# Odd line groups of a criss-cross attention kernel moved to partitions 32 to 127

## The chip, the cores and the metric

The kernel runs on one core of one Trainium2 chip. A core has TensorE (PE, with weight loads shown apart as PEld), VectorE (DVE), ScalarE (ACT), GpSimd (POOL) and SyncE (SP, which here only issues DMAs); SBUF has 128 partitions, and 16 DMA engines move data between it and DRAM. The metric is device time in microseconds, the median of several executions.

## The reference, cut to what matters

```python
# x: 8 images of 512 channels, 96 x 96 pixels, float32; C // 8 = 64 channels for q and k
q, k, v = (einsum('nchw,oc->nohw', x, w) + b for w, b in ((wq, bq), (wk, bk), (wv, bv)))
e_row = einsum('ncyx,ncyi->niyx', q, k)              # along the row of each pixel
e_col = einsum('ncyx,ncix->niyx', q, k)              # along its column, the pixel itself masked
attn  = softmax(concatenate([e_row, masked e_col], axis=1), axis=1)
a_row, a_col = attn[:, :96], attn[:, 96:]
out = einsum('niyx,ncyi->ncyx', a_row, v) + einsum('niyx,ncix->ncyx', a_col, v)
x = gamma * out + x
# then a whitening over all images: per group of 16 channels the mean and the 16 x 16
# covariance of x, its shrunk Cholesky factor L, and out = inverse(L) (x - mean)
```

## The kernel before

The eight images are worked on one after another; the whitening's last pass follows them. One image has these stages, in the order in which TensorE runs them:

1. The q and k projection (line 1012), 24 tiles of 384 pixels loaded by line 330.
2. The v stage, 36 tiles of 256 pixels (`for t in range(NT)`). `project_v` (line 981) computes v, ACT (line 519) and DVE (line 722) split it into a high and a low float16 half, and line 525 stores it to the DRAM tensor `v_dram` (512 bytes for one pixel and 128 channels: both halves). Beside it run the energies, the exponentials and the sums; then the attention is scaled on POOL (`stage`, line 465, into `pbuf`), turned by TensorE (`turn_attention`, line 1004, a transpose against the identity), and split into float16 halves by ACT (`turned_high`, line 535) and DVE (`turned_low`, line 783), back into the tensor `att`. After this, one line of the attention (96 positions i by 96 positions of the output) has i on partitions 0 to 95.
3. The aggregation. The work unit is a line group: 8 rows (or 8 columns) of the image for one block of 128 channels. There are 4 channel blocks `cc` with 12 groups of rows (a = 0 to 11) and 12 of columns (a = 12 to 23) each, 96 in all. Eighteen of the row groups (`EARLY`) are done inside the v stage (`aggregate_early`, line 1036); the other 78 (`GROUPS_LEFT`, index k) follow it. For each, SP loads v of the group from `v_dram` (`load_v`, line 383): 96 partitions (position along the line), 8 lines, 512 bytes each. In a row group these are 768 pieces of 512 bytes in DRAM, in a column group the 8 lines of a partition lie together, 4096 bytes. TensorE multiplies (`aggregate`, line 1071): 8 lines with 3 products of halves each, 24 matmuls with v as the weights and a contraction over 96 partitions, into one of two PSUM pairs, and DVE adds the result to the accumulator in `qk` (`accumulate`, line 779).
4. The turning of the result and the products for the covariance (lines 1081, 1091, 1093, with ACT line 651 and DVE line 880), woven between the groups: for channel block 0 from k = 19 on, for block 1 from k = 31 on, for block 2 from k = 55 on, and for block 3 after the last group. ACT stores the result to `y_dram` (line 645). The residual x of blocks 2 and 3 is loaded (line 348, issued by SP in one order with the v loads) and gets its bias on ACT (line 542) before the row groups of its block.

The 78 loads of v go to six slots in turn (`VS` = 6, `vin[k % 6]`): the two halves of `xt`, of `xs` and of `vbuf`, buffers of the v stage. A load with k of 6 or more waits until TensorE has finished the group that used its slot (line 375). The first six wait for the v stage: k = 0 and 1 for GpSimd's last use of `xt`, k = 2 and 3 for TensorE's last use of `xs`, and k = 4 and 5 for the last store of v to land (lines 379 to 381). The early groups use two slots, a view of `ytr` and `vearly`. The tensor `pbuf` has two uses: the staging of the attention in the v stage, and the third slot of turned results (`ytr_slots[2]`) in the aggregation.

All orders are written out by hand. Engines and queues run theirs in program order; a wait holds everything behind it on that engine.

Of the kernel before, what the change touches and what calls it, by code (L numbers as in the profile page):

```python
# [8 lines left out]
def criss_cross_whitening_kernel(nc, x, wq_t, bq, wk_t, bk, wv_t, bv, gamma, out):  # L9
# [9 lines left out]
    P = 128  # L19
# [28 lines left out]

    PAIR_A = NT
    EARLY = {25: ((0, 0), (0, 1)), 26: ((0, 2), (0, 3)), 27: ((0, 4), (0, 5)), 28: ((0, 6), (0, 7)), 29: ((0, 8),),  # L50
             30: ((1, 0), (1, 1)), 31: ((1, 2), (1, 3)), 32: ((1, 4), (1, 5)), 33: ((0, 9), (1, 6)), 34: ((1, 7),)}
    EARLY_GROUPS = [group for t in sorted(EARLY) for group in EARLY[t]]
    NE = len(EARLY_GROUPS)
    GROUPS_LEFT = [(1, 8), (1, 9), (0, 10), (1, 10), (0, 11), (1, 11)]
    GROUPS_LEFT += [(cc, a) for cc in range(2) for a in range(NG, 2 * NG)]
    GROUPS_LEFT += [(cc, a) for cc in range(2, KC) for a in range(2 * NG)]
    NA = len(GROUPS_LEFT)
    DONE = [max(k for k, (c, a) in enumerate(GROUPS_LEFT) if c == cc) + 1 for cc in range(KC)]
    assert sorted(EARLY_GROUPS + GROUPS_LEFT) == [(cc, a) for cc in range(KC) for a in range(2 * NG)]
    PAIR_USES = PAIR_A + NA  # L60
    PAIR_READY = NA
    LINES = 2 * NG
# [51 lines left out]
    with ctx:  # L114
# [3 lines left out]
        def sem(name):  # L118
# [16 lines left out]
        vearly = ctx.enter_context(nc.sbuf_tensor("vearly", [P, R * 2 * P], F16))  # L135
        vin_early = [ytr[:, :, :, 0:2 * P].rearrange("p u s c -> p (u s) c"), vearly[:, :].rearrange("p (r c) -> p r c", r=R)]

        pbuf = sb("pbuf", [P, 2 * RT * H])
        pstage = pbuf[0:H, :].rearrange("p (v r i) -> p v r i", v=2, r=RT)
        ytr_slots = [ytr[:, 0, :, :], ytr[:, 1, :, :],  # L140
                     pbuf[:, :].bitcast(F16)[:, 0:SB * GC].rearrange("p (s c) -> p s c", s=SB)]
        xmax = sb("xmax", [P, NQ])
# [35 lines left out]

        att_lines = att[0:H, :, :].rearrange("p o (l i) -> p (o l) i", i=H)

        att_parts = att[0:H, :, :].bitcast(F16).rearrange("p o (l h i) -> p (o l) h i", h=2, i=H)
        att4 = att[0:H, :, :].rearrange("p o (l i) -> p o l i", i=H)
        acc4 = qk[:, :, :].rearrange("p u (y x) -> p u y x", x=W)
        max_r, sum_r, max_c, sum_c, joint, fac_ct, fac_r, fac_c = (stat[0:H, i, :] for i in range(8))
# [63 lines left out]
        exp_done = sem("exp_done")  # L248
        masked = sem("masked")
        sums_done = sem("sums_done")  # L250
        stat_t = sem("stat_t")
        shift_done = sem("shift_done")
        shift_exp = sem("shift_exp")
# [59 lines left out]
        def _(sp):  # L313
# [9 lines left out]
            for n in range(0, N):  # L323
# [32 lines left out]
                def load_early(j):  # L356
                    cc, g = EARLY_GROUPS[j]
                    if j >= 2:
                        sp.wait_ge(early_ready, n * NE + (j - 1))
                    wait_rows_stored(g)  # L360
                    sp.dma_start(vin_early[j % 2][0:H, :, :], v_rows[n, cc, :, g * R:(g + 1) * R, :]).then_inc(early_loaded[j % 2], 16)

                for t in range(X_AHEAD, NT):
                    sp.wait_ge(xs_lo, n * UNITS + (t - 1) * SUB)
# [6 lines left out]
                def load_v(k):  # L371
                    cc, a = GROUPS_LEFT[k]
                    o, g = divmod(a, NG)
                    if k >= VS:
                        sp.wait_ge(pair_ready, n * PAIR_READY + (k - VS + 1))
                    elif k == 2:
                        sp.wait_ge(unit_read, n * UNITS + (UNITS + 4))
                        wait_rows_stored(g)
                    elif k == 4:
                        for u in range(2):  # L380
                            sp.wait_ge(v_stored[u], n * (8 * NT) + (8 * NT + 16))
                    lines = (v_rows, v_cols)[o][n, cc, :, g * R:(g + 1) * R, :]
                    sp.dma_start(vin[k % VS][0:H, :, :], lines).then_inc(v_loaded[k % VS], 16)

                sp.wait_ge(xs_lo, n * UNITS + UNITS)
                for u in range(2):
# [49 lines left out]
        def _(pool):  # L436
            pool.memset(ident[:, :], 1.0).then_inc(consts_made, 1)
            pool.memset(gram_sb[:, :, :], 0.0).then_inc(consts_made, 1)
            pool.memset(ones_sq, 1.0).then_inc(consts_made, 1)
            pool.memset(ones_row[:, :], 1.0).then_inc(consts_made, 1)  # L440
            pool.memset(off_diag[:, :], 1.0).then_inc(consts_made, 1)
# [6 lines left out]
            for n in range(0, N):  # L448
                def low_part(t, q):
                    pool.wait_ge(xs_hi, n * UNITS + t * SUB + (q + 1))  # L450
                    pool.tensor_tensor(xs[:, q, 1, :, :], xt[:, t % 2, :, q::SUB], xs[:, q, 0, :, :].bitcast(F32),  # L451
                                       ALU.subtract).then_inc(xs_lo, 1)

                def mask(g):
                    pool.wait_ge(exp_done, n * LINES + (NG + g + 1))
                    cols = att4[:, 1, g * R:(g + 1) * R, :]
                    pool.tensor_tensor(cols, cols, off_diag[:, :].unsqueeze(1).broadcast_to([H, R, H]), ALU.mult).then_inc(masked, 1)

                def stage(i):
                    if i < 2:  # L460
                        pool.wait_ge(factors, n * 2 + 2)
                    else:
                        pool.wait_ge(bank_ready, n * BANK_USES + (i - 1 + 2))
                    l = i * RT
                    pool.tensor_tensor(pstage[:, i % 2, :, :], att_lines[:, l:l + RT, :],
                                       factor[:, l:l + RT].unsqueeze(2).broadcast_to([H, RT, H]),
                                       ALU.mult).then_inc(staged, 1)

                for q in range(SUB):
                    low_part(0, q)  # L470
                for t in range(NT):
                    e, late = first_group(t), first_group(t - 1)
                    i = (t - T_FIRST) * TPT
                    if late is not None and late >= NG:
                        mask(late + 1 - NG)
                    if t + 1 < NT:
                        low_part(t + 1, 0)
                    for v in (2, 3):
                        if 0 <= i and i + v < NTR:
                            stage(i + v)  # L480
                    if e is not None and e >= NG:
                        mask(e - NG)
                    if t + 1 < NT:
                        low_part(t + 1, 1)
                    if t == F_TILE:
                        stage(0)
                        stage(1)
                    for v in (4, 5):
                        if 0 <= i and i + v < NTR:
                            stage(i + v)  # L490

        @block.scalar
        def _(act):
# [13 lines left out]
            for n in range(0, N):  # L507
# [24 lines left out]

                def turned_high(i):
                    act.wait_ge(bank_ready, n * BANK_USES + (i + 3))
                    nc.scalar.activation(att_parts[:, i * RT:(i + 1) * RT, 0, :],  # L535
                                         bank[0:H, i % 2, 0:RT * H].rearrange("p (r i) -> p r i", i=H),
                                         ACT.Copy, scale=ATT_UP).then_inc(bank_high, 1)

                def add_bias(cc, p):
# [150 lines left out]
        def _(dve):  # L690
# [26 lines left out]
            for n in range(0, N):  # L717
# [62 lines left out]

                def turned_low(i):
                    dve.wait_ge(bank_high, n * BANK_USES + (i + 1))
                    nc.vector.scalar_tensor_tensor(  # L783
                        att_parts[:, i * RT:(i + 1) * RT, 1, :], bank[0:H, i % 2, 0:RT * H].rearrange("p (r i) -> p r i", i=H), ATT_UP,
                        att_parts[:, i * RT:(i + 1) * RT, 0, :], ALU.mult, ALU.subtract).then_inc(bank_free, 1)

                def small(k, ins, base):
                    ins.then_inc(chain, 1)
# [165 lines left out]
        def _(pe):  # L954
# [18 lines left out]
            for n in range(0, N):  # L973
# [24 lines left out]
                    last.then_inc(lines_ready, 1)  # L998

                def turn_attention(i):  # L1000
                    pe.wait_ge(staged, n * NTR + (i + 1))
                    pe.wait_ge(bank_free, n * BANK_USES + (i + 1))
                    for r in range(RT):
                        last = nc.tensor.transpose(bank[0:H, i % 2, r * H:(r + 1) * H], pstage[:, i % 2, r, :], ident[0:H, 0:H])
                    last.then_inc(bank_ready, 1)

                def project_qk(t, u, load):
# [21 lines left out]
                def aggregate_early(j):  # L1029
# [3 lines left out]
                    pe.wait_ge(early_free, n * NE + (j + 1))  # L1033
                    for r in range(R):
                        for i, (vh, ah) in enumerate(((1, 0), (0, 1), (0, 0))):
                            last = nc.tensor.matmul(early_lines[:, r, :], vin_early[j % 2][0:H, r, vh * P:(vh + 1) * P],  # L1036
                                                    att_parts[:, g * R + r, ah, :], start=i == 0, stop=i == 2)
                    last.then_inc(early_ready, 1)

                for t in range(NT):  # L1040
# [21 lines left out]
                def aggregate(k):  # L1062
                    cc, a = GROUPS_LEFT[k]
                    v = k % VS
                    if k == 0:
                        pe.wait_ge(bank_free, n * BANK_USES + (BANK_G + 2))
                    pe.wait_ge(v_loaded[v], n * (NA // VS * 16) + (k // VS + 1) * 16)
                    pe.wait_ge(pair_free, n * PAIR_USES + (PAIR_A + k + 1))
                    for r in range(R):
                        for i, (vh, ah) in enumerate(((1, 0), (0, 1), (0, 0))):  # L1070
                            last = nc.tensor.matmul(agg_lines[k % 2][:, r, :],  # L1071
                                                    vin[v][0:H, r, vh * P:(vh + 1) * P],
                                                    att_parts[:, a * R + r, ah, :], start=i == 0, stop=i == 2)
                    last.then_inc(pair_ready, 1)

                def turn(cc, b):
# [82 lines left out]
```

## Time and profile before

| | |
|---|---|
| median of 3 runs | 5257.96 us (5248.59 to 5264.03) |
| the profiled execution | 5262.5 us |
| its span, first to last instruction | 5260.6 us |
| busy: PE, PEld, DVE, ACT, POOL | 4621.8, 3688.1, 3166.1, 2227.4, 1333.7 us |
| mean granted TensorE clock | 0.956 of full speed |
| moved by DMA | 1395.94 MB, 265 GB/s over the span |

```profile
PE   8997999899988998899979998899879998677776
PEclk9998999899998999899989998999989998899999
DMA  7679858995789677976799579967897679599999
GB/s 226 198 221 288 281 173 252 271 316 174 241 241 304 209 227 229 293 258 188 226 289 293 165 249 263 299 196 236 237 266 250 209 221 293 217 425 428 428 427 407
```

The lines cut the span into 40 slices of 131.5 us. A digit is a share in tenths: how busy TensorE was, the granted TensorE clock, the mean busy share of the 16 DMA engines; the last line is what these moved. An image takes a little over four slices. The last five slices are the final pass over all images.

### The profile page before, as it was taken

Reading aid. Unit: us, or ns where it says so; the run is one execution under the profiler, and the core shown is the slowest. Engines: PE = TensorE matmul, PEld = TensorE weight load, DVE = VectorE, ACT = ScalarE, POOL = GpSimd, SP = SyncE. Lnnn points to the kernel's source line nnn. Section 1 sums busy time; section 2 is a strip of 40 time slices with the busy share of each in tenths; the row PEclk is TensorE's granted clock in tenths of the full one; section 3 lists DMA queues with packets and bytes.
Section 4 is the critical chain, followed back from the end, with each engine's and each line's share of the span. In section 5 each row is a group of like instructions: output and inputs, shape, how many; then the busy total and the mean of one; then the engine's idle time right before and its main releaser. Section 6 shows DMA issues by size and latency. Waiting matters only on the chain.

```text
span 5260.6 us, 98161 instructions
## 1 busy us (share of the span) xinstructions
PE 4621.8 (88%) x41538; PEld 3688.1 (70%) x41538; DVE 3166.1 (60%) x3975; ACT 2227.4 (42%) x2943; POOL 1333.7 (25%) x1067
## 2 busy tenths in 40 slices
PE   8997999899988998899979998899879998677776
PEld 5777777777778677777777777777777777543333
DVE  6745784577556865577457855685557655533333
ACT  3643365235533453345533653355334543233332
POOL 1640056004610263015500560036201640000000
PEclk9998999899998999899989998999989998899999
DMA  7679858995789677976799579967897679599999
GB/s 226 198 221 288 281 173 252 271 316 174 241 241 304 209 227 229 293 258 188 226 289 293 165 249 263 299 196 236 237 266 250 209 221 293 217 425 428 428 427 407
DMA packets 862338, 1395.94 MB, mean 265 GB/s; under 512 B 42544, under 2 KB 731216, under 8 KB 830160
## 3 DMA queue, kind: packets, MB, share of 16 engines
q1 hardware_dynamic: 647536, 898.83, 57.3%
q10 hardware_dynamic: 214368, 490.83, 25.4%
q8 instruction: 332, 5.44, 0.4%
q14 instruction: 102, 0.84, 0.1%
HBM read 898.21 MB, written 453.55 MB: 257 GB/s over the span
## 4 chain that ended last, share of the span: by engine, by line
PE 55%; DMA 26%; DVE 11%; ACT 4%; issue 2%; POOL 1%; SPq 1%; ACTq 0%
PE pair L981 23%; DMA att<-y_dram 10%; PE bank L1012 9%; PE pair L1071 7%; DMA vbuf<-v_dram 5%; DMA xs<-v_dram 3%; PE misc L1091 3%; DMA xt<-v_dram 3%; PE bank L1081 2%; DMA qk<-x 2%; PE bank L1120 2%; ACT xs L512 2%; PE pair L1120 2%; PE bank L997 1%; PE misc L1036 1%
## 5 line engine op out<-in xcount | busy, mean ns | idle before, releaser
L451 POOL TENSOR_TENSOR xs<-xt,xs 128x512 fp32r<-128x512 f32 x576 | 858.7, 1492 | 2864.2 <-ACT xs L512 2863.1
L981 PE MATMUL pair<-wv_hi,xs 128*128 128x512 f32 x4608 | 1499.1, 398 | 52.9 <-POOL xs L451 37.6
L981 PEld LDWEIGHTS pair<-wv_hi,xs 128*128 128x128 f32 x4608 | 869.6, 189 | 263.4 <-POOL xs L451 38.4
L779 DVE SCALAR_TENSOR_TENSOR qk<-pair,cst,qk 128x768 f32<-128x768 f32 x624 | 634.7, 1017 | 536.9 <-PE pair L1071 536.4
L981 PE MATMUL pair<-wv_lo,xs 128*128 128x512 f32 x2304 | 902.2, 392 | 0.0
L512 ACT CAST xs<-xt 128x512 fp32r<-128x512 f32 x576 | 378.1, 658 | 863.6 <-PE pair L981 844.3
L651 ACT ACTIVATE ytr<-bank,cst 128x512 f16<-128x512 f32 x384 | 261.0, 686 | 797.2 <-PE bank L1081 414.2
L722 DVE SCALAR_TENSOR_TENSOR vbuf<-pair,cst,vbuf 128x512 f16<-128x512 f32 x576 | 404.2, 743 | 278.9 <-ACT vbuf L519 278.8
L942 DVE TENSOR_SCALAR att<-pair,cst 128x384 f32<-128x384 f32 x384 | 237.3, 618 | 459.7 <-PE pair L1120 459.7
L1012 PE MATMUL bank<-att,wqk 128*128 128x384 f32 x1536 | 500.4, 487 | 0.0
L981 PEld LDWEIGHTS pair<-wv_lo,xs 128*128 128x128 f32 x2304 | 435.6, 189 | 82.9
L783 DVE SCALAR_TENSOR_TENSOR att<-bank,att 96x384 f16<-96x384 f32 x384 | 194.4, 546 | 443.9 <-ACT att L535 443.9
L1120 PE MATMUL bank<-att,vbuf 128*128 128x384 f32 x720 | 302.9, 502 | 161.9 <-DMA att<-y_dram 161.9
L1012 PEld LDWEIGHTS bank<-att,wqk 128*128 128x128 f32 x1536 | 289.9, 190 | 199.3 <-issue 1.9
L675 ACT ACTIVATE att<-bank,cst 128x384 f32<-128x384 f32 x384 | 222.8, 580 | 476.0 <-DMA out<-att 317.3
L795 DVE TENSOR_REDUCE xmax<-att 128x1 f32<-128x1536 f32 x192 | 330.8, 1751 | 91.6 <-DMA att<-x 91.4
L1071 PE MATMUL pair<-att,vbuf 96*128 96x96 f16 x4992 | 285.5, 222 | 113.5 <-DMA vbuf<-v_dram 112.7
L542 ACT ACTIVATE qk<-qk,cst 128x1536 f32<-128x1536 f32 x192 | 297.0, 1568 | 165.0 <-DMA qk<-x 165.0
L1071 PE MATMUL pair<-att,xs 96*128 96x96 f16 x4992 | 283.5, 221 | 76.8 <-DMA xs<-v_dram 75.5
L1071 PEld LDWEIGHTS pair<-att,vbuf 96*128 96x128 f16 x4992 | 260.5, 107 | 129.0 <-DMA vbuf<-v_dram 126.3
L880 DVE SCALAR_TENSOR_TENSOR ytr<-bank,cst,ytr 128x512 f16<-128x512 f32 x384 | 283.3, 745 | 107.2 <-ACT ytr L651 107.2
L519 ACT ACTIVATE vbuf<-pair,cst 128x1024 f16<-128x1024 f32 x288 | 319.8, 1110 | 46.9 <-PE pair L981 28.4
(145 smaller groups left out, 6922.4 us busy)
## 6 DMA issues: line engine op xcount, KB each, us to landing
att<-x SPq DMA_DIRECT2D x192, 768.0 KB, 6.3
xt<-x SPq DMA_DIRECT2D x288, 512.0 KB, 4.3
v_dram<-vbuf ACTq DMA_DIRECT2D x288, 512.0 KB, 4.8
qk<-x SPq DMA_DIRECT2D x192, 768.0 KB, 9.1
y_dram<-qk ACTq DMA_DIRECT2D x192, 768.0 KB, 8.7
out<-att ACTq DMA_DIRECT2D x128, 1152.0 KB, 18.7
att<-y_dram SPq DMA_DIRECT2D x120, 1152.0 KB, 18.0
xt<-v_dram SPq DMA_DIRECT2D x208, 384.0 KB, 9.6
```

The lines of the kernel that those rows point to most:

```text
L451: pool.tensor_tensor(xs[:, q, 1, :, :], xt[:, t % 2, :, q::SUB], xs[:, q, 0, :, :].bitcast(F32), ALU.subtract).then_inc(xs_lo, 1)
L512: nc.scalar.copy(xs[:, q, 0, :, :], xt[:, t % 2, :, q::SUB]).then_inc(xs_hi, 1)
L519: nc.scalar.activation(vout[:, u, :, :, 0, :].rearrange("p k s c -> p s k c"), pair[:, u, :, :].rearrange("p s (k c) -> p s k c", c=P), AC ...
L542: nc.scalar.activation(piece, piece, ACT.Identity, bias=out_bias[:, cc:cc + 1]).then_inc(biased, 1)
L722: last = nc.vector.scalar_tensor_tensor(vout[:, u, :, q, 1, :], pair[:, u, q, :].rearrange("p (k c) -> p k c", c=P), v_up, vout[:, u, :, q ...
L779: nc.vector.scalar_tensor_tensor(dst, part, v_down, dst, ALU.mult, ALU.add).then_inc(pair_free, 1)
L795: nc.vector.tensor_reduce(xmax[:, j * QS + u:j * QS + u + 1], xq[:, u, :, :], AX.XY, ALU.max, apply_absolute_value=True).then_inc(x_seen, 1)
L880: nc.vector.scalar_tensor_tensor(ytr_slots[b % 3][:, :, P:2 * P], turn_ps[b % 3].rearrange("p (s c) -> p s c", c=P), y_up, ytr_slots[b % 3 ...
L981: last = nc.tensor.matmul(pair[:, t % 2, q, :], lhs, rhs, start=i == 0, stop=i == len(terms) - 1)
L1012: last = nc.tensor.matmul(bank[:, u % 2, 0:TQ], wqk[:, k, :], xq[:, u, k, :], start=k == 0, stop=k == KC - 1)
L1071: last = nc.tensor.matmul(agg_lines[k % 2][:, r, :], vin[v][0:H, r, vh * P:(vh + 1) * P], att_parts[:, a * R + r, ah, :], start=i == 0, st ...
L1120: nc.tensor.matmul(dst, wmat[:, cc, :], src[:, (2 * b + e) * FB:(2 * b + e + 1) * FB], start=True, stop=True).then_inc(fin_ready[e], 1)
```

## The change

Whether a line group is even or odd goes by its number a. Even groups are as before. For an odd group, v is loaded to partitions 32 to 127 and the attention is turned so that position i lies on partition 32 + i; partitions 0 to 31 of both hold zeros, and the matmul contracts over all 128 partitions. The zero rows of the attention come from the transpose itself: `pbuf` grows from 768 to 1024 columns so that each staged line has 32 zero columns ahead of its 96, and in odd groups the transpose reads all 128. GpSimd writes the zeros: in `pbuf` at the start of each image, in `vearly` once, and in the three odd slots `vin[1]`, `vin[3]`, `vin[5]` of each image after the v stage. So that a slot keeps its kind, the order of groups is changed a little: an odd group always takes an odd index. Four pairs of neighbours change places in all, and group (0, 11) comes to index 3, so that the wait for the last store of v moves from the load k = 4 to the load k = 3.

```diff
-             30: ((1, 0), (1, 1)), 31: ((1, 2), (1, 3)), 32: ((1, 4), (1, 5)), 33: ((0, 9), (1, 6)), 34: ((1, 7),)}
+             30: ((1, 1), (1, 0)), 31: ((1, 3), (1, 2)), 32: ((1, 5), (1, 4)), 33: ((0, 9), (1, 6)), 34: ((1, 7),)}
-    GROUPS_LEFT = [(1, 8), (1, 9), (0, 10), (1, 10), (0, 11), (1, 11)]
+    GROUPS_LEFT = [(1, 8), (1, 9), (0, 10), (0, 11), (1, 10), (1, 11)]
+    GAP = P - H
+    def filled(a):
+        return slice(GAP, P) if a % 2 else slice(0, H)
+    def spanned(a):
+        return slice(0, P) if a % 2 else slice(0, H)
...
-        pbuf = sb("pbuf", [P, 2 * RT * H])
+        pbuf = sb("pbuf", [P, 2 * RT * P])
+        gaps = pstage[:, :, :, 0:GAP]
...  load_early, SP
-                    sp.dma_start(vin_early[j % 2][0:H, :, :], v_rows[n, cc, :, g * R:(g + 1) * R, :])
+                    sp.dma_start(vin_early[j % 2][filled(g), :, :], v_rows[n, cc, :, g * R:(g + 1) * R, :])
...  load_v, SP
-                    elif k == 4:
+                    elif k == 3:
                         for u in range(2):
                             sp.wait_ge(v_stored[u], n * (8 * NT) + (8 * NT + 16))
-                    sp.dma_start(vin[k % VS][0:H, :, :], lines).then_inc(v_loaded[k % VS], 16)
+                    sp.dma_start(vin[k % VS][filled(a), :, :], lines).then_inc(v_loaded[k % VS], 16)
...  setup, GpSimd
+            pool.memset(vin_early[1][0:GAP, :, :], 0.0)
...  stage(i), GpSimd
-                    pool.tensor_tensor(pstage[:, i % 2, :, :], att_lines[:, l:l + RT, :],
+                    pool.tensor_tensor(pstage[:, i % 2, :, GAP:P], att_lines[:, l:l + RT, :],
...  start and end of each image, GpSimd
+                pool.wait_ge(ytr_free[2], n * (KC * NB // 3) + 1)
+                pool.memset(gaps, 0.0)
...
+                pool.wait_ge(xs_lo, n * UNITS + UNITS)
+                pool.memset(vin[1][0:GAP, :, :], 0.0).then_inc(slot_gaps, 1)
+                pool.wait_ge(unit_read, n * UNITS + (UNITS + 4))
+                pool.memset(vin[3][0:GAP, :, :], 0.0).then_inc(slot_gaps, 1)
+                pool.wait_ge(v_stored[1], n * (8 * NT) + (8 * NT + 16))
+                pool.memset(vin[5][0:GAP, :, :], 0.0).then_inc(slot_gaps, 1)
...  turned_high on ACT, turned_low on DVE alike
-                    nc.scalar.activation(att_parts[:, i * RT:(i + 1) * RT, 0, :],
-                                         bank[0:H, i % 2, 0:RT * H].rearrange("p (r i) -> p r i", i=H),
+                    side = spanned(i * RT // R)
+                    nc.scalar.activation(att_parts[side, i * RT:(i + 1) * RT, 0, :],
+                                         bank[side, i % 2, 0:RT * H].rearrange("p (r i) -> p r i", i=H),
...  turn_attention, TensorE
-                        last = nc.tensor.transpose(bank[0:H, i % 2, r * H:(r + 1) * H], pstage[:, i % 2, r, :], ident[0:H, 0:H])
+                        last = nc.tensor.transpose(bank[spanned(g), i % 2, r * H:(r + 1) * H],
+                                                   pstage[:, i % 2, r, 0 if g % 2 else GAP:P], ident[0:H, 0:H])
...  aggregate, TensorE (aggregate_early alike, without the wait)
+                    if k < VS and a % 2:
+                        pe.wait_ge(slot_gaps, n * (VS // 2) + (k // 2 + 1))
-                                                    vin[v][0:H, r, vh * P:(vh + 1) * P],
-                                                    att_parts[:, a * R + r, ah, :], start=i == 0, stop=i == 2)
+                                                    vin[v][spanned(a), r, vh * P:(vh + 1) * P],
+                                                    att_parts[spanned(a), a * R + r, ah, :], start=i == 0, stop=i == 2)
```

## Rows read from the trace of the kernel before

**Rows 1.** The chain that ended last: shares of the span by engine and line.
```profile
PE 55%; DMA 26%; DVE 11%; ACT 4%; issue 2%; POOL 1%; SPq 1%; ACTq 0%
by line: PE pair L981 23.4%; DMA att<-y_dram 9.9%; PE bank L1012 9.5%; PE pair L1071 7.2%; DMA vbuf<-v_dram 4.9%; DMA xs<-v_dram 3.4%; PE misc L1091 3.0%; DMA xt<-v_dram 2.9%; PE bank L1081 2.3%; DMA qk<-x 2.2%; issue 2.0%; PE bank L1120 1.
```

**Rows 2.** Windows: length, busy (instructions) per engine, clock, DMA share, GB/s.
```profile
371.00:410.00 39.00, 28.51 (x486) 26.17 (x485) 20.70 (x23) 1.11 (x1) 0.00 (x0) 0.82 0.97 233
410.00:443.00 33.00, 30.38 (x468) 27.43 (x467) 23.21 (x31) 14.53 (x20) 0.00 (x0) 1.00 1.04 349
443.00:568.00 125.00, 100.14 (x1576) 94.60 (x1573) 72.94 (x88) 40.16 (x47) 0.00 (x0) 0.85 1.00 274
```

**Rows 3.** Chain in order of time, first image: start, length, what.
```profile
374.32 4.54 DMA v_dram<-vbuf
378.92 3.98 DMA vbuf<-v_dram
...
390.32 8.30 DMA xt<-v_dram
398.67 1.21 PE pair L1071 x24
399.90 8.80 DMA xt<-v_dram
408.74 1.19 PE pair L1071 x24
...
442.55 15.51 DMA qk<-x
458.09 8.49 DMA y_dram<-qk
...
467.04 13.18 DMA vbuf<-v_dram
480.27 2.11 PE pair L1071 x24
```

**Rows 4.** DMA queue lines of 390 to 407 us: packets, MB, share of 16 engines.
```profile
q1 hardware_dynamic: 1173, 4.12, 102.3%
```

**Rows 5.** The same of 4650 to 4800 us, the final pass.
```profile
DMA packets 7825, 64.15 MB, mean 428 GB/s; under 512 B 867, under 2 KB 867, under 8 KB 867
```

**Rows 6.** The same of 548 to 560 us, the last column groups of image 1.
```profile
DMA packets 1042, 4.26 MB, mean 355 GB/s; under 512 B 146, under 2 KB 146, under 8 KB 1040
q1 hardware_dynamic: 724, 2.54, 65.4%
```

**Rows 7.** The same of 943.5 to 946 us, row loads alone in image 2.
```profile
q1 hardware_dynamic: 1187, 0.60, 104.5%
```

**Rows 8.** The same of 325.5 to 328.5 us, one early load alone.
```profile
q1 hardware_dynamic: 784, 0.39, 45.3%
```

**Rows 9.** The same of 443 to 568 us, channel blocks 2 and 3.
```profile
q1 hardware_dynamic: 21135, 24.59, 79.4%
qk<-x SPq DMA_DIRECT2D x7, 768.0 KB, 16.8
```

**Rows 10.** Timeline of SP, image 1: start, length, issue (times), idle before.
```profile
371.73 0.88 SPq L383 DMA_DIRECT2D xs<-v_dram  x2
378.92 0.89 SPq L383 DMA_DIRECT2D vbuf<-v_dram  x2
```

**Rows 11.** Timeline of TensorE behind them, the same columns.
```profile
376.32 4.02 PE L1071 MATMUL pair<-att,xs 96*128 96x96 f16 x48 [0.71 <-DMA xs<-v_dram]
382.95 4.02 PE L1071 MATMUL pair<-att,vbuf 96*128 96x96 f16 x48 [2.60 <-DMA vbuf<-v_dram]
```

**Rows 12.** Timeline of DVE, column groups of image 1.
```profile
390.33 2.07 DVE L779 SCALAR_TENSOR_TENSOR qk<-pair,cst,qk 128x768 f32<-128x768 f32 x2 [0.32 <-PE pair L1071]
392.71 1.02 DVE L779 SCALAR_TENSOR_TENSOR qk<-pair,cst,qk 128x768 f32<-128x768 f32 x1 [0.32 <-PE pair L1071]
394.32 1.02 DVE L779 SCALAR_TENSOR_TENSOR qk<-pair,cst,qk 128x768 f32<-128x768 f32 x1 [0.59 <-PE pair L1071]
```

**Rows 13.** Groups of weight loads and of GpSimd: shape, times, busy us, mean ns.
```profile
L1071 PEld LDWEIGHTS pair<-att,vbuf 96*128 96x128 f16 x4992 | 260.5, 107 | 129.0 <-DMA vbuf<-v_dram 126.3 <-issue 0.3
L1091 PEld LDWEIGHTS misc<-ytr 128*128 128x128 f16 x1536 | 156.8, 102 | 29.5 <-issue 7.9 <-DVE ytr L880 1.5
L438 POOL MEMSET gram_sb<- 128x1032 f32 x1 | 1.0, 962 | 0.0
```

**Rows 14.** Timeline of GpSimd at the end of the v stage, image 1.
```profile
365.35 1.31 POOL L451 TENSOR_TENSOR xs<-xt,xs 128x512 fp32r<-128x512 f32 x1
```

More of the change, by code:

```diff
@@ L59, in criss_cross_whitening_kernel @@
     assert sorted(EARLY_GROUPS + GROUPS_LEFT) == [(cc, a) for cc in range(KC) for a in range(2 * NG)]
+    assert all(j % 2 == a % 2 for groups in (EARLY_GROUPS, GROUPS_LEFT) for j, (_, a) in enumerate(groups))
+    GAP = P - H
[3 more added lines that the diff above has]
+        return slice(0, P) if a % 2 else slice(0, H)
     PAIR_USES = PAIR_A + NA
@@ L179, in criss_cross_whitening_kernel @@
         att_lines = att[0:H, :, :].rearrange("p o (l i) -> p (o l) i", i=H)
-        att_parts = att[0:H, :, :].bitcast(F16).rearrange("p o (l h i) -> p (o l) h i", h=2, i=H)
+        att_parts = att[:, :, :].bitcast(F16).rearrange("p o (l h i) -> p (o l) h i", h=2, i=H)
         att4 = att[0:H, :, :].rearrange("p o (l i) -> p o l i", i=H)
@@ L250, in criss_cross_whitening_kernel @@
         sums_done = sem("sums_done")
+        slot_gaps = sem("slot_gaps")
         stat_t = sem("stat_t")
@@ L360, in load_early @@
                     wait_rows_stored(g)
-                    sp.dma_start(vin_early[j % 2][0:H, :, :], v_rows[n, cc, :, g * R:(g + 1) * R, :]).then_inc(early_loaded[j % 2], 16)
+                    sp.dma_start(vin_early[j % 2][filled(g), :, :], v_rows[n, cc, :, g * R:(g + 1) * R, :]).then_inc(early_loaded[j % 2], 16)
                 for t in range(X_AHEAD, NT):
@@ L782, in turned_low @@
                     dve.wait_ge(bank_high, n * BANK_USES + (i + 1))
+                    side = spanned(i * RT // R)
                     nc.vector.scalar_tensor_tensor(
-                        att_parts[:, i * RT:(i + 1) * RT, 1, :], bank[0:H, i % 2, 0:RT * H].rearrange("p (r i) -> p r i", i=H), ATT_UP,
-                        att_parts[:, i * RT:(i + 1) * RT, 0, :], ALU.mult, ALU.subtract).then_inc(bank_free, 1)
+                        att_parts[side, i * RT:(i + 1) * RT, 1, :], bank[side, i % 2, 0:RT * H].rearrange("p (r i) -> p r i", i=H), ATT_UP,
+                        att_parts[side, i * RT:(i + 1) * RT, 0, :], ALU.mult, ALU.subtract).then_inc(bank_free, 1)
                 def small(k, ins, base):
@@ L1000, in turn_attention @@
                 def turn_attention(i):
+                    g = i * RT // R
                     pe.wait_ge(staged, n * NTR + (i + 1))
@@ L1035, in aggregate_early @@
                         for i, (vh, ah) in enumerate(((1, 0), (0, 1), (0, 0))):
-                            last = nc.tensor.matmul(early_lines[:, r, :], vin_early[j % 2][0:H, r, vh * P:(vh + 1) * P],
-                                                    att_parts[:, g * R + r, ah, :], start=i == 0, stop=i == 2)
+                            last = nc.tensor.matmul(early_lines[:, r, :], vin_early[j % 2][spanned(g), r, vh * P:(vh + 1) * P],
+                                                    att_parts[spanned(g), g * R + r, ah, :], start=i == 0, stop=i == 2)
                     last.then_inc(early_ready, 1)
```

## The prediction

> **What bounds the kernel now.** I read the chain that ended last first, then the stages by windows, then the DMA queues in single stretches, then single instructions. The chain is 55% TensorE and 26% DMA. Ten of these 26 points are the final pass, which the change does not touch; the loads of v into `vbuf`, `xs` and `xt` are 4.9, 3.4 and 2.9 points, and the residual load `qk<-x` is 2.2 [rows 1]. Together that is 13.4% of 5260.6 us = 705 us, or 88 us per image, in which TensorE stands still or runs behind a load. The windows say where. From 410 to 443 us TensorE is busy 30.4 of 33 us, so that stretch (turning block 0) is paced by the turning and not by loads. In 371 to 410 us it is busy 28.5 of 39, and in 443 to 568 us 100 of 125, with the DMA engines at a share of 0.97 and 1.00 and the clock at 0.82 and 0.85 [rows 2]. In both stretches the DMA engines are full, yet they move only 233 and 274 GB/s, where the final pass moves 428 [rows 5].
>
> The price of a packet says why. In 390 to 407 us only column loads of v are in flight: 1173 packets, 167 of them small ones of the completion count, so 1006 of 4 KB, at 102.3% of 16 engines for 17 us [rows 4]: 16 x 17 x 1.023 / 1006 = 277 ns each. At the final pass's 428 GB/s 4096 bytes would take 16 x 4096 / 428,000 us = 153 ns. That pass writes and reads 128 partitions, the v loads write 96. Row loads of v, 512-byte packets, behind each other cost 16 x 2.5 x 1.045 / 1187 = 35 ns [rows 7], and one such load alone costs 16 x 3 x 0.453 / 784 = 28 ns [rows 8]. Rows and columns read DRAM very differently but both come out near 242 GB/s (0.60 MB in 2.5 us, 4.12 MB in 17 us). What they share is the 96 partitions written. I read this as contention on the way into SBUF, among packets of v loads.
>
> **What the change does to it.** Consecutive loads will alternate between partitions 0 to 95 and 32 to 127, so that over two loads the outer 64 partitions get one share each and no side gets all three quarters every time. The bytes and the number of packets are the same. No row shows such a pair, so I bound the packet price. Upper end: 277 ns for columns and 35 for rows, nothing gained. Lower end: 153 and 28 ns. The nearest row is the stretch 548 to 560 us, where the same column loads run with stores (which read SBUF) taking a third of the engines: 16 x 12 x 0.654 = 125.6 us for 2.54 MB / 4096 = 620 packets, 202 ns [rows 6]. There too fewer v packets press on the same partitions at once. I take 202 ns for columns, 27% less, and for rows half of the way to the lone load, 10% less.
>
> [...]
>
> Stretch A, 371 to 410 us. From 390.32 to 408.74 us the chain is v loads, each with one group of matmuls behind it, 18.4 us [rows 3]. These are the eleven groups k = 8 to 18, 1.67 us each (two of DVE's additions start 1.61 us apart). With 27% less it is -5.0 us per image, 1.22 us each. The other engines allow that just so: with data at hand two additions follow each other in 2.07 us, and 24 matmuls take 1.19 [rows 3, 12], so I put their floor at 1.2. Eight images: -40 us.
>
> Stretch B, turning block 0: 0.
>
> Stretch C, 443 to 568 us. The chain's DMA part there is the 705 us less stretch A's 3.98 + 8.30 + 8.80 = 21.1 us per image (169 us): 536 us. It holds pieces like the residual's 15.51 and a v load's 13.18 us [rows 3], long because they stand in a full queue. How much of the queue is v? Queue q1 took 79.4% of 125 us, 99.3 us, for 24.59 MB; seven residual loads of 0.786 MB are 5.5 MB, at 428 GB/s 12.9 us; that leaves 86.4 us for 19.1 MB of v, 69% of the stretch [rows 9]. Half of these bytes are columns: 9.55 MB at the 244 GB/s of the pure stretch take 39.1 us, the rows the other 47.3. Less 27% and 10%: 10.6 + 4.7 = 15.3 of 86.4 us, 17.7%. The gain is 536 x 0.69 x 0.177 = 65 us. The 8.49 us of the store in the middle of the chain stay.
>
> The added wait. Load k = 3 used to go out with k = 2 at 371.73 us; now it waits for the last store of v, whose landing (374.32 + 4.54) releases SP at 378.92 [rows 3, 10]. Behind it on SP are k = 4 and 5, which waited for the same, so only this load is late. TensorE ran groups 2 and 3 in 376.32 to 380.34 and then stood 2.6 us for group 4 at 382.95 [rows 11]. After the change group 3 falls behind 382.95: one more group at 4.02 / 2 = 2.0 us, or one more load in the full queue at 1.6. I take 1.7 us, 14 us in all; bounds 0 (if stretch A drains faster anyway) and 4 us per image, if TensorE's second idle period also prolongs the low clock. Behind it are all later groups and DVE's additions, up to the first turning.
>
> Edits that cost nothing. Contraction over 128 rows: the 96-row weight load of line 1071 takes 107 ns on average, a 128-row one of line 1091 102 [rows 13]; the columns streamed stay 96. So the 128-column transposes too, and the ACT and DVE splits have more partitions but no more elements in any. The memsets: GpSimd writes 1032 float32 per partition in 0.96 us [rows 13]; a slot has 2048 float16 per partition, so 1 us by bytes, 1.9 by elements. It is idle after 366.66 us [rows 14]; `vin[1]` is ready by 368.6, `vin[3]`, released by what releases the loads at 371.73, by 373.6, and `vin[5]` by 378.9 + 1.9 = 380.8 [rows 10]; groups 3 and 5 start after 382.95, and group 1 after the v stage's end at about 371. Uncovered the last would cost up to 1.9 us per image. The `pbuf` gaps (256 elements) fall in GpSimd's idle time between images. The swapped early groups wait for the same residual piece in either order.
>
> Sum: -40 - 65 + 14 = -91 us, from 5262.5 to 5171.5. The profiled execution is 4.5 us over the median, so 5167; I say 5170 us, its own range 5130 to 5215.
>
> **The rivals.** *Full relief:* columns at 153 ns, rows at 28. Stretch A stops at the engines' floor, 11 x (1.67 - 1.2) = 5.2 us per image or -42; C: 0.45 x 39.1 + 0.2 x 47.3 = 27 of 86.4 us, 31%, 536 x 0.69 x 0.31 = -115. With +14: -143, about 5115. For it: 428 GB/s is reached elsewhere. [...] *Only at the seam:* each engine has six 4 KB packets of a load (96 / 16) and takes loads in order, so all engines are inside the same load nearly always, and only two of twelve packets meet the other kind: 27% / 6 = 4%. A -6, C 536 x 0.69 x 0.04 = -15, +14: -7, 5251. For it: loads of one queue drain in order; against: with six in flight, packets overlap (share over 1). [...]
>
> *Slower:* the limit is not on the SBUF side at all (both kinds read `v_dram` at a pitch of 48 KB), packets keep their price, and the late load k = 3 stays: +14 us, 5272, up to +32 (5290) with the low clock. It decides from the point where relief is under 1.7 us per image, or 2% of the v packets' time. Against: rows 6 has the same reads at 202 ns. That odd groups would fail to move their writes is excluded by the edit to the load itself.
>
> **How the numbers follow.** Forecast 0.50, full relief 0.15, seam 0.15, slower 0.20. This kernel's runs tell about 0.3%, 16 us, from no change (5242 to 5274). The forecast and full relief are faster; of the seam a third is faster, half the same; of the last case, whose +14 lies at the edge, 0.08 is the same and 0.12 slower, with 0.01 of the seam. Faster 0.70, same 0.17, slower 0.13. The range reaches down into full relief, 5090, and up to the late load with no relief, 5277.
>
> **What would show it.** Column loads alone in stretch A at about 320 GB/s and 202 ns instead of 244 and 277; DVE's additions there 1.2 to 1.3 us apart; row loads at 32 ns; stretch C about 8 us shorter with its clock above 0.85; stretch B of the same length; the issue of k = 3 at the landing of the last store, and TensorE idle about 4.5 us after group 2. It is wrong if columns stay near 244 GB/s, or if they speed up and stretch C does not shorten because the residual and the store set it.

## The result: 14 us faster, a sixth of what was forecast

The changed kernel took 5244.07 us (median of 20 runs, 5231.16 to 5254.66) against 5258.32 (20 runs, 5248.35 to 5269.26): ratio 0.9972, 95% interval 0.9964 to 0.9980. That is 10 to 19 us less. The forecast was 5170; the case "only at the seam" had 5251.

The page after, from parts 1, 2 and 4 (columns as before; line 1098 is the old 1071, 1004 the old 981):

```profile
span 5247.6 us, 98194 instructions
PE 4594.9 (88%) x41538; PEld 3649.9 (70%) x41538; DVE 3165.9 (60%) x3975; ACT 2218.8 (42%) x2943; POOL 1380.5 (26%) x1100
PEclk9998999899999999899989999999989998899999
GB/s 227 199 223 292 279 170 255 279 308 174 242 243 303 210 225 230 298 256 187 228 287 298 163 248 264 300 197 233 240 270 249 214 218 291 217 424 428 428 428 415
PE 57%; DMA 24%; DVE 10%; ACT 4%; issue 2%; POOL 2%; SPq 1%; ACTq 0%; POOLq 0%; DVEq 0%
```

Transfers lost two points of the chain to TensorE [rows 1]; the GB/s of the slices are nearly those of before. Busy times are nearly those of before: TensorE's is 27 us less at a slightly higher mean granted clock (0.964 against 0.956), ACT's 9 us less, and GpSimd's 47 us more for its memsets.

The stages, summed over the eight images, are cut at fixed instructions of DVE's timeline: its memset of the third slot of turned results, and the additions to the covariance of blocks 0, 1, 2 and 3. "A and B" runs from the first to the second of these marks, and so on. One profile of each kernel.

| us, eight images | v stage | A and B | C, first half | C, second half | last block | final pass |
|---|---|---|---|---|---|---|
| before | 2824.2 | 541.6 | 599.6 | 393.6 | 162.3 | 739.3 |
| changed | 2823.2 | 530.2 | 594.7 | 401.9 | 162.4 | 735.3 |

A and B lost 11 us where -26 were forecast (-40 for A, +14 for the wait). Not all of that need be the change: in the two experiments below whose total time does not move, A and B take 545.5 (only the wait) and 535.3 us (only the order in DRAM). C as a whole rose by 3 where -65 were forecast. The second half of C varies by such amounts without a change to it (it is 399.0 us in the experiment below that changes only the order in DRAM and 398.0 in the one that changes only the wait), so its +8 is not put down to the change.

The windows of image 1 (columns as in [rows 2]) and the queue in the stretch of pure column loads:

```profile
369.50:407.50 38.00, 26.09 (x485) 23.55 (x483) 20.66 (x22) 1.11 (x1) 3.59 (x2) 0.91 0.95 241
407.50:440.50 33.00, 30.35 (x467) 27.41 (x465) 23.01 (x30) 14.31 (x20) 0.00 (x0) 1.00 1.04 350
440.50:563.50 123.00, 97.58 (x1582) 92.14 (x1578) 73.37 (x89) 40.42 (x47) 0.00 (x0) 0.89 1.03 278
...
DMA packets 1242, 4.37 MB, mean 257 GB/s; under 512 B 181, under 2 KB 181, under 8 KB 1240
q1 hardware_dynamic: 1240, 4.34, 102.0%
```

The last two are of 388 to 405 us: 16 x 17 x 1.020 / (1240 - 181) = 262 ns per packet, where [rows 4] gave 277. In this stretch the price fell by 5%, not by 27%. The queue is as full as before, and loads come 1.54 us apart (1059 packets in 17 us) instead of 1.62.

One stretch is a weak measure of so small a step. From 15 to 31 us after DVE's memset of the third slot, only column loads of v are in flight in each of the eight images. There the price was 250 to 285 ns before, 268 on average, and 238 to 262 after, 250 on average. The kernel below that moves only a wait, and no load, gives 258 ns in the very stretch of [rows 4]

```profile
q1 hardware_dynamic: 1255, 4.40, 102.0%
```

(180 of these are small) and 270 over its eight images; another that leaves the column loads alone (only rows cut) gives 258 over eight, and a second kernel with alternation 262. So what alternation took off the column price lies between nothing and 7%.

### The profile page after: what moved, and what is told of

Same layout as the page of the kernel before. It is cut to its first block, busy times and chain, and to the rows that moved or that the text cites. A ratio compares the mean times of both kernels' runs of the same rounds, so it can differ in the third digit from the quotient of the medians.

```text
span 5247.6 us, 98194 instructions
## 1 busy us (share of the span) xinstructions
PE 4594.9 (88%) x41538; PEld 3649.9 (70%) x41538; DVE 3165.9 (60%) x3975; ACT 2218.8 (42%) x2943; POOL 1380.5 (26%) x1100
## 4 chain that ended last, share of the span: by engine, by line
PE 57%; DMA 24%; DVE 10%; ACT 4%; issue 2%; POOL 2%; SPq 1%; ACTq 0%; POOLq 0%; DVEq 0%
PE pair L1004 24%; DMA att<-y_dram 10%; PE bank L1037 9%; PE pair L1098 7%; DMA xs<-v_dram 4%; PE misc L1118 3%; DMA vbuf<-v_dram 3%; PE bank L1108 3%; DMA xt<-v_dram 3%; DMA qk<-x 2%; PE bank L1147 2%; PE bank L1020 2%; DVE qk L801 2%; PE misc L1020 2%; PE pair L1147 2%
## 5 line engine op out<-in xcount | busy, mean ns | idle before, releaser
L806 DVE SCALAR_TENSOR_TENSOR att<-bank,att 128x384 f16<-128x384 f32 (+1 forms) x384 | 194.5, 546 | 441.2 <-ACT att L557 441.2
L1098 PE MATMUL pair<-att,xs 96*128 96x96 f16 (+1 forms) x4992 | 288.0, 222 | 127.2 <-DMA xs<-v_dram 116.0
L1098 PEld LDWEIGHTS pair<-att,xs 96*128 96x128 f16 (+1 forms) x4992 | 262.0, 107 | 144.6 <-DMA xs<-v_dram 105.9
L1098 PE MATMUL pair<-att,vbuf 96*128 96x96 f16 (+1 forms) x4992 | 276.6, 219 | 84.0 <-DMA vbuf<-v_dram 83.3
```

What stands on the lines that cost most here:

```text
L1098: last = nc.tensor.matmul(agg_lines[k % 2][:, r, :], vin[v][spanned(a), r, vh * P:(vh + 1) * P], att_parts[spanned(a), a * R + r, ah, :], ...
```

## The experiments

Ratios are to the kernel before, run on the same chip, with 95% intervals. The diffs are condensed to the loads and waits in question. The price of a column packet is worked out as above, from the stretch of pure column loads in image 1 (for the kernels with a cut load, too); where it says "over eight images" it is the mean of the same stretch of each image.

### Which side of the transfer sets the price

The first theory to test was the one under the whole forecast: the 277 ns come from writing 96 partitions. Its rival was DRAM.

```diff
 column loads only
-    v_cols[n, cc, :, g * R:(g + 1) * R, :]                  # 96 pieces of 4 KB, 48 KB apart
+    v_flat[n, cc, g]                                        # the same, 4 KB apart
```

> The kernel before, with one edit: a column load reads 96 pieces of 4096 bytes that follow each other in DRAM (pitch 4 KB) instead of lying 48 KB apart; partitions 0 to 95, bytes and number of packets are the same, and the values are other ones, so the output isn't the reference's. Theory S (the price of 277 ns per packet comes from writing 96 partitions): 277 ns and 244 GB/s stay in the stretch of pure column loads, total time within 0.3% of before. Theory D (it comes from reading DRAM at that pitch): the price falls to 153 to 200 ns, 300 GB/s or more, and the total falls by 40 to 100 us.

Measured: 5259.91 us, ratio 1.0009 (0.9998 to 1.0019); 258 ns per packet, and 258 over eight images (242 to 283). That is no lower than the 258 of the kernels that leave the column loads alone, so no effect of DRAM order on the price is shown, and none on the total. The fall to 153 to 200 ns that the rival needs is excluded.

```diff
 column loads only
-    dma_start(vin[k % VS][0:H, :, :], v_cols[n, cc, :, g * R:(g + 1) * R, :])
+    dma_start(vin[k % VS],            v_rowcol[n, first:first + P, g * R:(g + 1) * R, :])   # 128 rows
```

> The kernel before, with one edit: a column load writes all 128 partitions (32 more packets of 4096 bytes, the next rows at the same pitch of 48 KB), a third more bytes; for channel block 3 it takes the last 128 rows, so the output isn't the reference's. Theory S: 128 partitions fit the 16 engines as the final pass's do, the packet price falls to 155 to 170 ns, a load takes 128 x 160 / 16 = 1.28 us of the queue instead of 96 x 277 / 16 = 1.66, rate about 400 GB/s; total 40 to 90 us less than before in spite of the bytes. Theory D: 277 ns stay, a load takes 2.2 us, the total rises by 100 to 200 us.

Measured: 5197.63 us, ratio 0.9887 (0.9872 to 0.9902), with a third more bytes. The queue from 390 to 405 us:

```profile
DMA packets 1658, 6.09 MB, mean 406 GB/s; under 512 B 178, under 2 KB 178, under 8 KB 1656
q1 hardware_dynamic: 1655, 6.05, 101.3%
```

16 x 15 x 1.013 / (1655 - 178) = 165 ns. So the same engines read the same kind of DRAM pieces at 406 GB/s when they write 128 partitions, and at 244 when they write 96. The first theory holds: the price lies on the SBUF side. This run alone would leave a doubt, since such a load also has 128 pieces for the 16 engines and not 96; the two kernels with 64 partitions below remove it, because they differ in nothing but where they write.

### Was the second step, from relief to time, right?

```diff
 column loads only
-    dma_start(vin[k % VS][0:H, :, :],   v_cols[n, cc, :, g * R:(g + 1) * R, :])
+    dma_start(vin[k % VS][0:H, 0:6, :], v_cols[n, cc, :, g * R:g * R + 6, :])
```

> The kernel before, with column loads of 6 of their 8 lines (packets of 3072 bytes, 25% fewer bytes; the matmuls use what is left in the slot for the other two, so the output isn't the reference's). It gives by force nearly the relief for columns that I forecast (27%) and so tests how relief turns into time. If my second step was right: stretch A about 5 us per image shorter and stretch C about 5 us, together 70 to 85 us less. Rival: other work takes over and only a third of it comes out, 20 to 35 us less; then the conversion was wrong as well as the size of the relief.

Measured: 5150.12 us, ratio 0.9798 (0.9784 to 0.9813), 106 us less. Relief of this size in column loads is worth even more than I had worked out. In the one profile, A and B are 36 us shorter and the first half of C 86. The conversion is not what failed.

### The wait of load k = 3

```diff
-                    elif k == 4:
+                    elif k == 3:
```

> The kernel before, load k = 3 waits for the last store of v as in the changed kernel, nothing else. My price: 1.7 us per image, 14 us in all (ratio 1.0027). Rival: the store lands earlier when only one load of 384 KB is beside it (in the changed kernel 3.1 us after its issue instead of 4.5), which gives back most: 0 to +5 us.

Measured: 5262.83 us, ratio 1.0007 (0.9995 to 1.0019), that is -3 to +10 us; 14 lie outside. SP's timeline in the kernel with nothing but this wait:

```profile
370.79 6.03 SPq L383 DMA_DIRECT2D xs<-v_dram  x2
376.87 1.35 SPq L383 DMA_DIRECT2D vbuf<-v_dram  x2
```

The line of two issues is now 6 us long: k = 2 goes out at its start, k = 3 at its end. The chain of the same kernel has the store that releases it:

```profile
373.38 3.06 DMA v_dram<-vbuf
```

It took 3.06 us where it took 4.54 before [rows 3], with one load of 384 KB less beside it. Loads 4 and 5 go out behind load 3, 3.49 us after the store's start where it was 4.60, so 1.1 us sooner. Groups 4 and 5, on TensorE's timeline,

```profile
382.61 4.02 PE L1071 MATMUL pair<-att,vbuf 96*128 96x96 f16 x48
```

start 9.2 us after the store's start, where it was 8.6 [rows 3, 11]. Of the 2.0 us of the late group 0.6 are left in this image.

```diff
 in the changed kernel
-                    elif k == 3:
+                    elif k == 4:
+                    g = 9 if k == 3 else g
```

> The changed kernel without the late load: load k = 3 takes the lines of group 9 again, whose stores have landed, and waits only for TensorE as before (group (0, 11) is left out of the result, so the output isn't the reference's). If the wait costs 14 us and alternation gives 28: ratio to before 0.9946. If the wait costs nothing: 0.997, like the changed kernel.

Measured: 5240.36 us, ratio 0.9970 (0.9956 to 0.9983), the changed kernel's 0.9972 again. The 14 us of gain do not come from the wait, and no larger gain is hidden behind it. What the new order of the groups is worth by itself was not run.

### Why alternation brings so little

If the price hangs on where a load writes, half-height loads show it best. In these three only the 64 partitions differ that column loads write.

```diff
 column loads only, v_cols[n, cc, 0:64, ...]
+    vin[k % VS][0:64]                       # p1
+    vin[k % VS][32:96]                      # p2
+    vin[k % VS][64 * (k % 2):][:64]         # p3: 0 to 63, 64 to 127, in turn
```

> The kernel before, column loads to partitions 0 to 63 only (64 packets of 4096 bytes; the matmuls use what is left in the slot for the rest, so the output isn't the reference's). [...] Theory Q (fewer than 128 partitions are slow, wherever they are): 255 to 275 ns.

> The same, with the 64 partitions 32 to 95 instead of 0 to 63; nothing else differs. [...] Theory Q: as with 0 to 63.

> The same, even k to partitions 0 to 63 and odd k to 64 to 127. It asks whether neighbouring loads that press on different halves help each other. Seam theory (all engines are in the same load most of the time): the price of p1 less 0 to 10%. Full overlap: 155 to 200 ns.

One profile and one run of each, from 388 to 398 us, in this order:

```profile
q1 hardware_dynamic: 631, 2.07, 96.7%
```
```profile
q1 hardware_dynamic: 594, 1.95, 67.1%
```
```profile
q1 hardware_dynamic: 673, 2.20, 86.9%
```

Less 125, 119 and 137 small packets these are 306, 226 and 259 ns per packet. They are not taken at the same load of the queue, though: DVE's additions come two in 2.38 us in all three, so the engines set the pace and the queue of the second and third is only 67% and 87% full. From 384 to 394 us the first and the third are both nearly full,

```profile
q1 hardware_dynamic: 635, 2.08, 98.7%
```
```profile
q1 hardware_dynamic: 709, 2.31, 97.8%
```

which less 128 and 144 small packets is 311 and 277 ns. The times were 5210.6, 5085.3 and 5145.7 us (before, beside them: 5260.3). Between partitions 0 to 63 and 32 to 95 lie 125 us with the same bytes, packets and issues. In their profiles 116 of these lie in the first half of C (567.9 and 451.7 us for eight images) and 6 in A and B. That the destination alone makes the difference is thereby shown. Theory Q, 255 to 275 ns for any DMA of fewer than 128 partitions wherever it writes, is excluded by 306 and 226. Why the places differ is open: no trace here shows which engine takes which packet or where packets meet. My own figures were estimates from the final pass's 153 ns: up to twice that for 0 to 63, 275 to 306 ns, where 306 were measured, and about that for 32 to 95, 155 to 180. The middle came out at 226 ns, well above these, even with the queue a third empty; what it still pays for is open.

And alternation? Loads that lie wholly on one half and take turns gain 11% with a full queue (311 to 277 ns; 15% in the later stretch), not half. In time they gain 65 of the 125 us. So two loads in flight do help each other in part. The rest I read as packets of a load that meet packets of the same load, which is the seam rival's idea with a larger share relieved than its 2 packets in 12; no trace shows which packets meet. Halves of 64 in turn gained 11 to 15%, and the changed kernel's loads of 96, of which 64 partitions are common to both kinds, at most 7%.

### Cutting the load instead

If packets of one load meet each other, the load has to be cut so that its pieces don't. Where the cut lies should decide. What the expectations call theory P is my estimate that a DMA to 32 to 95 costs about the final pass's 153 ns per packet and one to 0 to 31 up to twice that; no run had shown either.

```diff
+    for a0, a1 in ((0, 64), (64, H)):       # e6; e7: ((0, 32), (32, H))
+        dma_start(vin[k % VS][a0:a1, :, :], lines[a0:a1])      # row and column loads
```

> The kernel before, with each v load issued as two DMAs, one to partitions 0 to 63 and one to 64 to 95; same bytes, same packets. Theory S with a cause inside the load: all 16 engines now press on the same half at a time, the price per packet rises above 277 ns (300 to 400), total 30 to 150 us more. Theory D: the price stays, total within 0.5% (SP has 624 more issues of 0.4 us, of which it has the time).

> The kernel before, each v load issued as two DMAs, to partitions 0 to 31 and 32 to 95, with the reference's output. Against the split at 64 (275 ns per column packet) only the cut is moved. [...] So per column load 4 packets per engine at about 160 ns and 2 at up to 300, 207 ns on average or up to 230; stretch A's loads 1.25 to 1.4 us apart, total 30 to 80 us less. Rival Q (any DMA of fewer than 128 partitions pays about 275 ns, for whatever reason): 275 ns as with the split at 64, total +5 to +20 us for the added issues.

Measured: cut at 64, 5269.17 us, ratio 1.0017 (1.0001 to 1.0033), 275 ns. Cut at 32, 5175.86 us, ratio 0.9840 (0.9824 to 0.9857). The price at 64 didn't rise to 300 as expected; that the uncut load had been nearly as badly placed would explain it, but is not shown. The gain at 32 is there, but the price of column packets in the pure stretch is not what fell: 265 ns, and 258 over eight images, within reach of (4 x 226 + 2 x 306) / 6 = 253 (an estimate from the kernels with 64 partitions, with 0 to 31 priced like 0 to 63) but far from my 207 to 230, and no lower than in kernels whose column loads are uncut. No run shows the 160 and 300 ns that the 207 is added up from: 32 to 95 alone came to 226 ns, 0 to 63 to 306. So how the cut acts in a pure column stretch stays open. The rate rose where row loads and the residual share the queue. From 442 to 455 us with the cut at 32, and from 444 to 457 before:

```profile
DMA packets 4035, 3.48 MB, mean 268 GB/s; under 512 B 182, under 2 KB 3771, under 8 KB 4033
```
```profile
DMA packets 3188, 3.07 MB, mean 236 GB/s; under 512 B 95, under 2 KB 2926, under 8 KB 3187
```

The first half of C took 517.9 us for eight images, against 599.6 before and 596.6 with the cut at 64. To tell rows from columns, each was cut alone:

> The kernel before with the cut at 32 in the row loads only. Cut in all loads gave 0.984. If rows carry the gain (their queue moved 262 instead of 235 GB/s in the stretch with the residual, while columns went only from 277 to 265 ns): 0.985 to 0.989. [...]

> The same cut in the column loads only. If rows carry the gain: 0.996 to 1.001. If both alike: 0.992.

Measured: rows 5227.88 us, ratio 0.9936 (0.9923 to 0.9949); columns 5244.82, 0.9969 (0.9956 to 0.9982). Rows carry more, but neither the 0.985 to 0.989 for rows that carry the gain nor the 0.992 each for equal shares holds: the two gains sum to 0.95% and both cuts together give 1.6%. The first half of C shows the same: 572.5 us with the rows cut, 577.6 with the columns, 517.9 with both. Badly placed pieces of one kind hold up the other where they share the queue. The two kernels with 64 partitions show it directly: only their column loads differ, and the residual's median time to landing from 442 to 492 us is, for 0 to 63 and for 32 to 95,

```profile
qk<-x SPq DMA_DIRECT2D x5, 768.0 KB, 17.2
```
```profile
qk<-x SPq DMA_DIRECT2D x6, 768.0 KB, 9.1
```

Whether they raise each other's price or only stand ahead of each other in the queue, these rows don't separate.

The same cut on top of the alternation, and then 128-partition column loads as well:

```diff
 in the changed kernel
+    for a0, a1 in ((32, 96), (96, P) if a % 2 else (0, 32)):                # e8
+    # e9, e10: column loads to [0:128] where neighbouring rows exist, e9 as two DMAs of 4 lines
```

> The changed kernel with each v load issued as two DMAs: the middle, partitions 32 to 95, and the outer 32, 0 to 31 for even groups and 96 to 127 for odd ones; the reference's output. [...] Rival Q: 265 to 275 ns, total between the changed kernel and 15 us above it.

> The changed kernel with v loads cut at 32 and 96 as before, and with column loads to all 128 partitions where the rows beside the wanted ones exist (even groups of channel blocks 0 to 2, odd ones of 1 to 3; the rows that are too many meet the attention's zero rows, so the output is the reference's), as two DMAs of 4 lines each. Theory P and the runs so far (128-partition columns 165 ns, cut rows 20% cheaper) add up: 110 to 150 us less than before, ratio 0.972 to 0.979. Rival: the engines' own pace (1.2 us per group, 2.0 with turning) takes over and it stays at the 0.980 of the cut with alternation.

> As the last one, but the column loads to 128 partitions go as one DMA of 4096-byte packets instead of two of 2048. If the halving ate the gain (its packets cost 135 ns for 2048 bytes against 165 for 4096): ratio 0.970 to 0.978. If the stretches are bounded by something else by then: 0.979 to 0.982 as before.

Measured: e8 5153.60 us, ratio 0.9799 (0.9783 to 0.9815); e9 5164.82, 0.9811 (0.9797 to 0.9825); e10 5151.63, 0.9787 (0.9771 to 0.9803). e8 and e10 are not told apart. By their ratios they beat the kernel before by 106 and 112 us and the changed kernel by 91 and 97; e8 is the simpler. e9 and e10 stay near the 0.979 to 0.982 that their expectations gave to a bound other than the column loads. The 135 ns of e10's expectation is no price of 2048-byte packets: in e9 it is the mean over packets of both sizes (386 to 398 us). Nearly all of its packets are of 2048 bytes from 400 to 404 us,

```profile
DMA packets 803, 1.49 MB, mean 372 GB/s; under 512 B 93, under 2 KB 93, under 8 KB 803
q1 hardware_dynamic: 803, 1.49, 102.9%
```

which is 16 x 4 x 1.029 / (803 - 93) = 93 ns each; two of them take 186, one of 4096 bytes in e4 165. The gain of e8 over e7, which has no alternation, is 0.4%, about as much as alternation brought alone. The column price in e8 is 262 ns, so my estimate of 190 to 215, made in the same way as the 207 and shown by no run, missed in size, while the 40 to 100 us less that I expected with it came out just past the edge, 106 us by the ratio.

## Why the prediction was wrong, step by step

- **What bounds the kernel:** right. The v loads are short of bandwidth because of the partitions that they write: 406 GB/s at 128 partitions against 244 at 96 (261 with DRAM in order), and 125 us between loads of 64 partitions that differ only in where they write.
- **The price of a packet after the change:** this step failed. I took 202 ns from the stretch with stores beside the column loads [rows 6] as the nearest row. It measures something else: there the stores hold a third of the engines' time and the queue of the v loads 65.4%, which I read as fewer v packets under way at once. The changed kernel shows nearly the same price in such a stretch (540 to 558 us: 211 ns) and 262 in the pure one. Alternation does not thin out the packets; it only changes which partitions the next load writes, and mostly the packets that meet seem to be those of one load. The forecast's 27% was 5% in this stretch and at most 7% over eight images. That packets of one load meet each other is supported by the cuts at 32 and 64 (first half of C 517.9 and 596.6 us); what a cut does to the price in the pure stretch is open, as said above. I had the argument for this in the seam rival and gave it 0.15; its six packets per engine, with two of twelve relieved, are an estimate that no run shows.
- **Rows, 10%:** not there in the one stretch that can be compared. Row loads alone in image 2, from 938.4 to 940.9 us, are at 16 x 2.5 x 1.103 / 1259 = 35 ns as in [rows 7], and C as a whole got no shorter in the profile.

```profile
q1 hardware_dynamic: 1259, 0.63, 110.3%
```

- **From relief to time:** right in kind, and rather too small: a quarter fewer column bytes gave 106 us, where I had expected 70 to 85. By that rate the 5% is worth about 21 us and 7% about 30, an estimate; 14 (10 to 19) were measured, the wait included.
- **The added wait, 14 us:** mis-sized. Alone it costs -3 to +10 us. The step left out that the store waited for would itself be faster with one load less beside it: it lands 1.5 us sooner.
- **Free edits:** right. GpSimd's memset of a slot took 1.79 us and was done before its group, and TensorE's 128-row matmuls show no other pace:

```profile
370.33 1.79 POOL L509 MEMSET xs<- 32x2048 f16 x1 [3.27 <-PE pair L1004]
376.05 1.79 POOL L511 MEMSET vbuf<- 32x2048 f16 x1 [3.93 <-DMA v_dram<-vbuf]
```
```profile
373.00 1.18 PE L1098 MATMUL pair<-att,xt 128*128 128x96 f16 x24 [1.70 <-DVE vbuf L744]
374.02 1.19 PE L1098 MATMUL pair<-att,xs 96*128 96x96 f16 x24
380.01 2.08 PE L1098 MATMUL pair<-att,xs 128*128 128x96 f16 x24 [4.80 <-DMA xs<-v_dram]
```

A group takes 1.18 us over 128 rows and 1.19 over 96; from 370 to 376 us the granted clock is 1.00, and the 2.08 us of the third line fall where it is 0.50 (380.0 to 382.1 us). The idle time of 4.80 us before group 3 is near the 4.5 foretold, and stretch B is as long as before: from DVE's first turned result to its first addition to the covariance 29.9 us in both.

## What to carry to other kernels

When a full queue moves far less than it does elsewhere in the same trace (here 244 GB/s against 428), ask also which partitions its transfers write, not only how many bytes or packets they have, and test it with one probe that only shifts the destination (here worth 125 us). Where a transfer was cut counted for more here than taking turns between transfers: cutting each 96-partition load at partition 32 was worth 1.6%, cutting it at 64 nothing, and alternating whole loads 0.3%. A packet price read from a stretch with other traffic was no measure of what another placement gives: 202 ns beside the stores, 262 for alternating loads alone. And a price of one stretch, which ran from 250 to 285 ns over the images of one execution here, has to be read in all of them before a step of 5% is believed.

## What was not expected of the hardware

- Column loads of 64 partitions cost 306 ns per 4 KB packet on partitions 0 to 63 (queue 97% full) and 226 ns on 32 to 95 (67%), and the median landing in `vbuf` was 5.4 us against 3.3 (388 to 398 us). One run of each; the kernels took 5210.6 and 5085.3 us.
- Loads of a third more bytes to all 128 partitions were faster than those to 96: 128 packets at 165 ns take 1.32 us of 16 engines, 96 at 277 take 1.66.
- Cutting rows and columns together gave more (1.6%) than the two alone in sum (0.95%).
